# Turning the first tile's probabilities between the last scores, and another order on ScalarE around the third layer norm

### What does this kernel compute?

```python
def reference(x, ctx_1024, fside_BxSxS2_0, ...):
    x = x + _L0_xattn_ref(_layernorm(x), ctx_1024, ctx_1024, ...)   # 8192 keys
    x = x + _L0_attn_ref(_layernorm(x), L0_attn_W_qkv, L0_attn_b_qkv)
    x = x + _L0_ffn_ref(_layernorm(x), L0_ffn_gate_w, ...)
    return x

def _L0_attn_ref(x, W_qkv, b_qkv):
    q, k, v = jnp.split(jnp.einsum('bsd,ed->bse', x, W_qkv) + b_qkv, 3, axis=-1)
    score = jnp.where(causal, jnp.einsum('bqd,bkd->bqk', q, k), -jnp.inf)
    attn = jax.nn.softmax(score / math.sqrt(512), axis=-1)
    return jnp.einsum('bqk,bkd->bqd', attn, v)

def _L0_ffn_ref(x, ...):       # 8 experts, 2 for each token, and a shared expert
    ...
    shared = (silu(x_flat @ shared_gate_w.T) * (x_flat @ shared_up_w.T)) @ shared_down_w.T
    return out + sigmoid(x_flat @ shared_expert_gate_w.T) * shared
```

### What was edited?

TensorE turns the first tile's probabilities between the third and the fourth tile's scores, and VectorE makes their remainder before it treats the fourth tile's scores; `pT_lo` lies elsewhere, since `aq_lo` is still read at that time. On ScalarE the second shared weights (`shared_high(1)`) move behind the first root of the third layer norm, and the weights of the first two tiles and their copies stand closer together, with the roots of the third and fourth tile later. The fillers go from 5, 8, 3 to 5, 2, 5.

```diff
-WARM3 = (5, 8, 3)
+WARM3 = (5, 2, 5)
...
-        pT_lo = at("pT_lo", [P, ST, S], F32R, 56)
+        pT_lo = at("pT_lo", [P, ST, S], F32R, 144)
...
             act.wait_ge(sc_psum, ST)
             shared_high(0)
+            evacuate_pT(ST - 2, DOWN[ST - 2])
             act.activation(std[:, 0:1], ident[:, 0:1], ACT.Sqrt)
-            evacuate_pT(ST - 2, DOWN[ST - 2])
-            shared_high(1)
             evacuate_pT(ST - 1, DOWN[ST - 1])
             root(3, 0, DOWN[0])
+            shared_high(1)
+            root(3, 1, DOWN[1])
             for n in range(2):
-                root(3, n + 1, DOWN[n + 1])
                 normal(3, n, DOWN[n])
+            root(3, 2, DOWN[2])
             for n in range(2):
                 evacuate_lnT(3, n, DOWN[n], l_hi, 4)
+            normal(3, 2, DOWN[2])
             root(3, 3, DOWN[3])
-            for n in range(2, ST):
-                normal(3, n, DOWN[n])
+            normal(3, 3, DOWN[3])
             for n in range(2, ST):
                 evacuate_lnT(3, n, DOWN[n], l_hi, 4)
...
                 mm.then_inc(sc_psum, 1)
-
-            def turn_probs(n, i):
...
+                if n == ST - 2:
+                    turn_probs(0, DOWN[0])
...
             for n, i in enumerate(DOWN):
-                turn_probs(n, i)
                 if n >= 1:
+                    turn_probs(n, i)
                     attend(n - 1, DOWN[n - 1])
             attend(ST - 1, DOWN[ST - 1])
...
+            for n, i in enumerate(DOWN):
+                w = (i + 1) * P
+                if n == ST - 1:
+                    turned_low(0, DOWN[0])
+                dve.wait_ge(sc_psum, n + 1)
...
-            for n in range(2):
-                turned_low(n, DOWN[n])
+            turned_low(1, DOWN[1])
```

More of the change, by code:

```diff
@@ L1006, in _, with turn_probs @@
                               lambda k: both(lnT_hi, lnT_lo, k, 0, S), KC).then_inc(qkv_psum, 1)
+            def turn_probs(n, i):
+                pe.wait_ge(probs_ready, n + 1)
+                for k in range(i + 1):
+                    mm = pe.transpose(ps[:, i, k * P:(k + 1) * P], probs[:, i, k * P:(k + 1) * P], ident[:, :])
+                mm.then_inc(pT_psum, 1)
             for n, i in enumerate(DOWN):
@@ L1471, in _ @@
                                          op1=ALU.subtract).then_inc(qk2_lo_ready, 1)
[L1472 to L1477, removed]
             def turned_low(n, i):
@@ L1483, in turned_low @@
                                   ALU.subtract).then_inc(pT_lo_ready, 1)
+            for n, i in enumerate(DOWN):
[3 more added lines that the diff above has]
+                dve.wait_ge(sc_psum, n + 1)
+                step(dve.tensor_tensor(ps[:, 4 + i, i * P:w], ps[:, 4 + i, i * P:w], causal[:, :], ALU.add))
+                step(dve.tensor_reduce(mcol[:, i:i + 1], ps[:, 4 + i, 0:w], AX_X, ALU.max))
+                dve.tensor_scalar(nbias[:, i:i + 1], mcol[:, i:i + 1], -SCALE, None, ALU.mult).then_inc(nbias_ready, 1)
             def self_attended(n, i):
```

### Where does the old version spend its time?

The page is one execution under the profiler, slowest core; times in us unless marked ns, Lnnn a source line. Parts: engine busy times, 40 slices in busy tenths (PEclk is TensorE's granted clock), DMA queues, the critical chain, the costliest instruction groups (busy, mean ns, idle before and its releaser), DMA issues.

```text
span 706.7 us, 9958 instructions
## 1 busy us (share of the span) xinstructions
PE 694.4 (98%) x3245; PEld 574.3 (81%) x3245; DVE 555.2 (79%) x702; ACT 336.6 (48%) x451; POOL 197.8 (28%) x144
## 2 busy tenths in 40 slices
PE   7999999999999999999999999999999999999997
PEld 7888888888887788888888888888888888788885
DVE  6577888878989998899996753759534799899897
ACT  4322222222245555556663333643233588888872
POOL 4345444454430000000000000426785111211245
PEclk9999999999999999999999999999999999999999
DMA  8046667767742236432210702504200799999984
GB/s 315 0 162 209 223 214 246 247 219 233 233 139 90 89 120 264 156 115 89 89 59 1 282 1 95 209 39 161 106 4 2 296 340 354 384 395 352 410 305 150
DMA packets 38686, 130.70 MB, mean 185 GB/s; under 512 B 6658, under 2 KB 10756, under 8 KB 35588
## 3 DMA queue, kind: packets, MB, share of 16 engines
q1 hardware_dynamic: 35828, 124.45, 48.8%
q0 software_dynamic: 1536, 4.20, 1.8%
q10 hardware_dynamic: 1296, 1.71, 0.7%
HBM read 120.89 MB, written 9.46 MB: 184 GB/s over the span
## 4 chain that ended last, share of the span: by engine, by line
PE 92%; DVE 5%; issue 1%; ACT 1%; DMA 0%; DVEq 0%
PE ps L926 22%; PE ps L893 8%; PE ps L889 8%; PE ps L890 8%; PE ps L1137 5%; PE ps L825 5%; PE ps L827 5%; PE ps L826 5%; PE ps L1107 4%; PE ps L1118 3%; PE ps L1116 3%; PE ps L1117 3%; PE ps L1124 1%; PE ps L1042 1%; PE ps L835 1%
## 5 line engine op out<-in xcount | busy, mean ns | idle before, releaser
L431 POOL TENSOR_TENSOR c_lo<-ring,c_hi 128x512 fp32r<-128x512 f32 x64 | 85.6, 1338 | 101.5 <-ACT c_hi L548 101.5
L548 ACT ACTIVATE c_hi<-ring 128x512 fp32r<-128x512 f32 x64 | 40.4, 633 | 128.1 <-PE ps L893 101.8
L436 POOL TENSOR_TENSOR w_lo<-raw,w_hi 128x1024 fp32r<-128x1024 f32 x11 | 26.8, 2438 | 263.5 <-ACT w_hi L675 247.8
L889 PE MATMUL ps<-qk_hi,c_hi 128*128 128x512 f32 x256 | 100.2, 391 | 0.1
L890 PE MATMUL ps<-qk_lo,c_hi 128*128 128x512 f32 x256 | 99.6, 389 | 0.0
L1302 DVE TENSOR_TENSOR runmax<-runmax,att 128x512 f32<-128x512 f32 x64 | 91.3, 1427 | 6.0 <-DVE att L1296 3.2
L1610 DVE TENSOR_TENSOR wu_lo<-raw_u,wu_hi 128x2048 fp32r<-128x2048 f32 (+1 forms) x33 | 69.7, 2112 | 15.3 <-ACT wu_hi L685 14.8
L893 PE MATMUL ps<-qk_hi,c_lo 128*128 128x512 f32 x256 | 68.4, 389 | 0.0
L1296 DVE SCALAR_TENSOR_TENSOR att<-ring,beta,ps 128x512 f32 (+1 forms) x64 | 47.8, 747 | 23.5 <-PE ps L893 23.1
L926 PE MATMUL ps<-p_hi,d_hi 128*128 128x512 f32 x256 | 64.2, 393 | 0.6 <-DVE ps L1379 0.6
L926 PE MATMUL ps<-p_hi,d_lo 128*128 128x512 f32 x256 | 63.3, 389 | 0.0
(11 more groups left out here) (305 smaller groups left out, 1477.9 us busy)
## 6 DMA issues: line engine op xcount, KB each, us to landing
ring<-stream SPq DMA_DIRECT2D x64, 512.0 KB, 3.6
raw_u<-up_in SPq DMA_DIRECT2D x22, 1024.0 KB, 6.8
raw_d<-down_in SPq DMA_DIRECT2D x33, 512.0 KB, 7.1
ring<-ctx_in SPq DMA_DIRECT2D x32, 512.0 KB, 3.3
raw<-shared_in SPq DMA_DIRECT2D x11, 768.0 KB, 4.5
raw_u<-up_last_in SPq DMA_DIRECT2D x11, 768.0 KB, 6.7
slots<-blank SPq DMA_DIRECT2D x15, 256.0 KB
late<-wqkv_in SPq DMA_DIRECT2D x1, 3072.0 KB, 10.1
```

The source lines that it names most:

```text
L431: pool.tensor_tensor(c_lo[:, s % 2, :], ring1[:, s, 0, :], c_hi[:, s % 2, :].bitcast(F32), ALU.subtract).then_inc(lo1_ready, 1)
L548: act.activation(c_hi[:, s % 2, :], ring1[:, s, 0, :], ACT.Copy).then_inc(hi1_ready, 1)
L889: pe.matmul(ps[:, s, :], hi, qk_hi[:, k, :], start=(k == 0), stop=False)
```

### How fast was the old version?

| | |
|---|---|
| median of 3 runs | 709.54 us (708.83 to 711.53) |
| profiled execution | 708.38 us, its span 706.7 us |
| TensorE busy | 694.4 us (98%) |
| VectorE, ScalarE, GpSimd busy | 555.2, 336.6, 197.8 us |
| chain that ended last | PE 92%, DVE 5%, issue 1%, ACT 1% |
| 430 to 450 us: TensorE, VectorE, ScalarE busy | 18.92, 8.66, 10.63 us |
| 450 to 460 us: TensorE, VectorE, ScalarE busy | 9.89, 8.57, 5.90 us |
| granted TensorE clock | 1.00 |

### What was predicted before the run?

The prediction took TensorE to bound the kernel where the change acts. It put 1.2 us on the gap ahead of attention and 1.0 us net on fillers and order, 2.1 us together, giving 707.4 us, range 705.9 to 709.1.

### What happened to the run time?

The edit hardly moved the run time (-0.4%).

The kernel became a little faster: 706.3 us median (705.45 to 707.1, 6 runs) against 709.2 us (707.29 to 711.53, 6 runs) for the kernel before; ratio 0.996, 95% interval 0.9946 to 0.9975. That is 2.9 us, and the interval allows 1.8 to 3.8 us. The profiled execution's span went from 706.7 to 703.7 us.

What follows compares the result with a forecast made beforehand.

Steps and rivals of the forecast that it cites:

- The gap ahead of attention: Before the first attention product, TensorE idles 1.08 us; turning before the fourth tile's scores brings that product 1.2 us earlier.
- That attention would then end 1.2 us earlier by the turn itself: Attention keeps its order, matmul after matmul, so its end also comes 1.2 us earlier, near 452.0.
- The fillers and ScalarE's order: Behind attention, earlier weights on ScalarE and fillers 5, 2, 5 start the shared experts 1.0 us net earlier.
- the last filler: Last filler before the shared experts, grown from 3 to 5: some 0.4 us added, against about 1.35 off the middle one.
- The rest: From the shared experts' start TensorE is busy without waits to the last unit, so the 2.1 us arrive at the end.
- The feared loss of step in the expert stage: Crowded expert stage, DMA, VectorE and ScalarE nearly full too, falls out of step: costs 3 us, giving 712.5 us.

Runs made afterwards that it cites:

- the kernel with the order alone: ScalarE's new order and fillers 5, 2, 5, with turn and remainder as in the kernel before; 707.82 us, ratio 0.9979 to that kernel.

### Why was the prediction right?

The prediction said 707.4 us, 2.1 us less than the 709.54 it started from, within 705.9 to 709.1, with 0.86 for a change below 0.5%. Measured were 706.3 us and 2.9 us less (1.8 to 3.8 by the interval). Against the 19 later runs of the kernel before (708.65 us) it is 2.35 us. The main cause is two waits of TensorE in the short stretch from the self-attention's scores to the shared expert's first products, both taken away: 1.08 us of idle time for ScalarE's copy and VectorE's remainder of the first tile's turned probabilities, and a wait for ScalarE's rows of the third layer norm, which filler matmuls covered. From the first score matmul to the first matmul of the router's logits the kernel took 26.69 us before and 24.23 after: 2.46 us, which reach the end, since what follows takes 244.07 us before and 244.22 after. Of the 3.0 us by which the profiled span is shorter, 0.69 had been won before the change acts, in the opening of the kernel. They belong to that execution: its span of 703.7 us is the shortest of the kernel's six, the others took 704.4 to 705.4.

- **The gap ahead of attention, forecast at 1.2 us.** The forecast was that the first tile's copy and remainder would hide behind the last tile's scores. They did: with the early turn alone, attention's first product came 1.31 us earlier, counted from the first score matmul. TensorE had idled 1.08 us there.
- **That attention would then end 1.2 us earlier by the turn itself.** This step was incomplete. With the turn alone attention's last matmul started only 0.75 us earlier (16.15 us after the first score matmul, against 16.90); with the turn and ScalarE's new order, and the old fillers, 1.30 (15.60). In the old order ScalarE loads the root's table, 1.28 us, ahead of the third tile's copy of turned probabilities. Before, ScalarE had the time for it; once TensorE ran 1.3 us ahead it no longer had, and TensorE idled 0.50 us ahead of the last tile. The number came out by luck: the change also moves the copy ahead of the table, a part of the diff that the prediction did not price. The chain of waits of the kernel with the turn alone names the table load, and its copy of the last tile, behind the second shared weights, was done 0.87 us before VectorE took it up (451.01 and 451.88). So the table load is the likely cause of the 0.55 us; no run moves that load alone or the second weights alone, so it is not shown by an experiment.
- **The fillers and ScalarE's order, forecast at 1.0 us.** Measured were 1.18 us, and only for both together. From attention's last matmul to the shared expert's first it was 5.04 us with the old order and the old fillers, 5.04 with the new order and the old fillers (20.64 less 15.60, with the early turn), 4.97 with the old order and the new fillers (21.87 less 16.90, with the late turn), and 3.86 with both, whether the turn was early or late. Each alone meets the other as the next limit: shorter fillers alone became 0.95 us of idle time on ScalarE's weighted rows, and the new order with the old fillers left ScalarE waiting 1.13 us for a turn that stood behind the filler. The mis-sized term is the last filler: it was charged 0.4 us for its growth from 3 to 5, but with 3 TensorE waits for ScalarE's copy of the second tile anyway. With the early turn and the new order, from the turn of the second tile's rows to the shared expert it is 1.38 us with 3 (19.26 to 20.64) and 1.52 with 5 (17.94 to 19.46), so the growth cost 0.14 us. With 3 the shared expert's first matmul starts 0.14 us behind the end of that copy (457.21 and 457.07), as it does in the kernel before (457.88 and 457.74). Fewer fillers cost TensorE no rate: the shared expert's 128x256 matmuls behind them take 0.28 us before and after.
- **The rest, forecast to pass the saving on.** It did. In all six traced kernels the time from the first logit matmul to the end of the span lies between 243.97 and 244.22 us. The feared loss of step in the expert stage, 3 us, did not come.

The sum of the parts is 0.75 us for the turn, 0.55 for ScalarE's order under it, and 1.18 for order and fillers together: 2.48 to the shared expert's first matmul. They are differences of the same starts and so add up by themselves; from there to the first logit matmul it is 4.75 us before and 4.77 after, which leaves 2.46.

The Trainium skill, page "ScalarE: Activation LUTs", section "What ACT_TABLE_LOAD costs", puts a table load at about 1283 ns and a whole switch, with a drain, at 2.66 us. The trace agrees with the first (1.28 us). It shows no drain: the load begins 0.02 us behind the copy ahead of it (447.59 to 447.61), and the next root starts at 448.90, 0.01 us after the load's end. So the switch cost 1.31 us here, and the measurement decides.

The Trainium skill, page "Perfetto Trace Analysis", section "Identifying the Most-Contended Engine", says that the busy share of matmuls is not a good measure of how close a kernel is to the roofline, since pipelined matmuls look smaller in the trace. This case agrees on the measure, for another reason: the profile shows TensorE busy for 98% before and after, and of the 2.46 us that the stretch lost, 1.27 counted as busy (25.50 us of TensorE's time there before, 24.23 after), 0.88 of it in the rows of the fillers that covered a wait (4.05 us before, 3.17 after).

### What carries over to other kernels?

A filler that keeps an engine busy hides a wait: ask when the data behind it is ready, and shorten filler and wait in the same step, since here either alone won less than 0.1 us and both together 1.18. When an engine is made earlier, look at the fixed work of its partners ahead of their next answer; here a table load of 1.28 us, harmless before, stood in the chain where 0.56 of 1.31 us were lost again. Where runs scatter by more than the change is worth, count from a landmark just ahead of the change: the pieces of the stretch that kernels share agreed to 0.03 us between traces where whole runs differed by microseconds.

### What did the runs show of the hardware?

The six traced executions differ ahead of the change, and they do so from their first microseconds on. (The slowest executions of the kernel before, at 711.5 us and more, were not traced.) The first score matmul starts anywhere between 435.25 and 436.89 us in the six traces, though the six kernels do the same work up to there. ScalarE's copy of the fourth block of query weights already carries the same difference (to 0.05 us). Its rows in the kernel before, the kernel after, and the kernel with the order alone (timelines of ScalarE):

```profile
13.29 0.62 ACT L527 ACTIVATE wq_hi<-wq 128x512 fp32r<-128x512 f32 x1
```

```profile
12.65 0.62 ACT L527 ACTIVATE wq_hi<-wq 128x512 fp32r<-128x512 f32 x1
```

```profile
14.26 0.62 ACT L527 ACTIVATE wq_hi<-wq 128x512 fp32r<-128x512 f32 x1
```

From these to the first score matmul it is 422.65, 422.60 and 422.63 us. So an offset of up to 1.6 us that exists at 13 us runs through 420 us undiminished. TensorE's own rows show what goes with it. The eight filler matmuls ahead of the first query products, in the kernel after, the kernel before, and the kernel with the order alone:

```profile
9.04 1.06 PE L836 MATMUL ps<-ident,ones 128*128 128x128 f32 x8
```

```profile
10.02 1.34 PE L835 MATMUL ps<-ident,ones 128*128 128x128 f32 x8
```

```profile
10.05 1.91 PE L836 MATMUL ps<-ident,ones 128*128 128x128 f32 x8
```

All six executions begin with matmuls at about half pace: the first twelve fillers take 2.93 us in each, where ten in the third layer norm take 1.27 or 1.28. In the kernel after the full pace is there from 6.89 us (its first four transposes take 0.66 us, in the others 1.11 or 1.12). In the kernel before it comes within the fillers above, and with the order alone only in the products behind them. The later the full pace comes, the later the first score matmul, in all six. The opening loads do not explain the order: ScalarE's first copy of query weights, which waits for their load, starts at 8.20 us in the kernel after and at 7.54 in the kernel before. The granted clock reads 1.00 in all these stretches, so it does not show the change of pace, and no run here varies when it comes.
